# Features laid as one row per partition, and middle tiles rounded in halves, in a graph diffusion kernel

**Trace summary.** How to read it: one execution, slowest core, us unless ns; L and a number is a source line. 1 busy time by engine, 2 the same in 40 slices (tenths; PEclk the granted TensorE clock), 3 DMA queues, 4 the chain that set the end, 5 groups by cost and what they waited for, 6 DMA issues and landing times.

```text
span 376.3 us, 4297 instructions
## 1 busy us (share of the span) xinstructions
PE 363.3 (97%) x1615; PEld 296.3 (79%) x1615; DVE 326.5 (87%) x297; ACT 269.6 (72%) x210; POOL 0.7 (0%) x6
## 2 busy tenths in 40 slices
PE   7899899999999999999999999999999999999992
PEld 5578578888888888888888888888888888888881
DVE  3788788889999997987979799898989989899883
ACT  4776777787898976868777786776867668676730
POOL 0000000000000000000000000000000000000000
PEclk9999999999999999999999999999999999999998
DMA  7999999999999999999999989999999999999700
GB/s 239 405 398 397 412 408 403 417 411 420 421 424 420 410 388 421 339 394 360 373 413 347 415 334 340 428 323 425 370 392 415 365 422 341 423 388 395 297 28 28
DMA packets 26148, 138.71 MB, mean 369 GB/s; under 512 B 2832, under 2 KB 6928, under 8 KB 11280
## 3 DMA queue, kind: packets, MB, share of 16 engines
q1 hardware_dynamic: 26128, 138.44, 92.9%
HBM read 136.33 MB, written 2.10 MB: 368 GB/s over the span
## 4 chain that ended last, share of the span: by engine, by line
PE 84%; DMA 9%; DVE 3%; ACT 1%; SPq 1%; issue 1%; DVEq 0%
PE ps_acc L357 28%; PE ps_acc L346 27%; PE ps_acc L349 27%; DMA raw<-in_a_wide 9%; DVE a_lo L260 2%; PE ps_turn L338 2%; ACT a_hi L191 1%; SPq L165 1%; DVE rows L301 0%; SPq L149 0%; DVE stat L287 0%; DVE rows L280 0%; DVE x_lo L252 0%; ACT sums L199 0%; DVE mean_var L293 0%
## 5 line engine op out<-in xcount | busy, mean ns | idle before, releaser
L260 DVE TENSOR_TENSOR a_lo<-raw,a_hi 128x2048 fp32r<-128x2048 f32 (+2 forms) x142 | 290.2, 2077 | 38.5 <-ACT a_hi L191 37.9
L191 ACT ACTIVATE a_hi<-raw 128x2048 fp32r<-128x2048 f32 (+2 forms) x142 | 245.4, 1749 | 53.4 <-PE ps_acc L349 27.9
L346 PE MATMUL ps_acc<-a_hi,x_hi 128*128 128x512 f32 x256 | 101.6, 397 | 4.2 <-ACT a_hi L191 3.9
L346 PE MATMUL ps_acc<-a_hi,y_hi 128*128 128x512 f32 x256 | 100.4, 392 | 0.0
L349 PE MATMUL ps_acc<-a_hi,x_lo 128*128 128x512 f32 x256 | 99.8, 390 | 0.0
L349 PE MATMUL ps_acc<-a_hi,y_lo 128*128 128x512 f32 x256 | 99.7, 389 | 0.0
L357 PE MATMUL ps_acc<-a_lo,x_hi 128*128 128x512 f32 x256 | 69.3, 391 | 0.3 <-DVE a_lo L260 0.2
L357 PE MATMUL ps_acc<-a_lo,y_hi 128*128 128x512 f32 x256 | 68.5, 389 | 0.0
L346 PEld LDWEIGHTS ps_acc<-a_hi,x_hi 128*128 128x128 f32 x256 | 48.1, 188 | 18.0 <-ACT a_hi L191 4.7
L357 PEld LDWEIGHTS ps_acc<-a_lo,x_hi 128*128 128x128 f32 x256 | 47.5, 188 | 11.8 <-DVE a_lo L260 2.2
L357 PEld LDWEIGHTS ps_acc<-a_lo,y_hi 128*128 128x128 f32 x256 | 48.0, 188 | 10.1
(11 more groups left out here) (18 smaller groups left out, 32.7 us busy)
## 6 DMA issues: line engine op xcount, KB each, us to landing
raw<-in_a_rows SPq DMA_DIRECT2D x64, 1024.0 KB, 8.3
raw<-in_a_cols SPq DMA_DIRECT2D x32, 1024.0 KB, 7.8
raw<-in_a_wide SPq DMA_DIRECT2D x20, 1024.0 KB, 12.4
raw<-in_a_wide SPq DMA_DIRECT2D x22, 512.0 KB, 11.7
out<-rows SPq DMA_DIRECT2D x8, 256.0 KB, 7.8
x_raw<-in_x SPq DMA_DIRECT2D x7, 256.0 KB, 13.1
raw<-in_a_wide SPq DMA_DIRECT2D x4, 256.0 KB, 3.8
x_raw<-in_x SPq DMA_DIRECT2D x1, 192.0 KB, 5.5
```

The source lines that it names most:

```text
L191: nc.scalar.activation(a_hi[:, u % SPLIT, cols(u, h)], raw[:, u % RAW, cols(u, h)], ACT.Copy)\
L260: nc.vector.tensor_tensor(a_lo[:, u % SPLIT, cols(u, h)], raw[:, u % RAW, cols(u, h)], a_hi[:, u % SPLIT, cols(u, h)].bitcast(F32), ALU.su ...
L346: nc.tensor.matmul(acc, side_hi[:, tile], part, start=k == 0, stop=False)
```

**Timings so far.**

- time, median of 3 runs: 377.76 us (377.59 to 378.23)
- profiled execution: 378.08 us, span 376.3 us
- TensorE busy: 363.3 us (97%), granted clock 0.996
- VectorE busy: 326.5 us (87%)
- ScalarE busy: 269.6 us (72%)
- 0 to 60 us: TensorE busy: 54.78 us
- 60 to 80 us: TensorE busy, DMA: 20.00 us, 406 GB/s
- 200 to 376 us: TensorE busy, DMA: 169.36 us, 341 GB/s
- `a_hi` L191 in a_wide, 128x1024 and 128x2048: 1.06 and 1.92 us
- `a_lo` L260 in a_wide, 128x1024 and 128x2048: 1.23 and 2.29 us
- `x_hi` L183 and `x_lo` L252, 128x512: 0.61 and 0.69 us
- four matmuls of `a_lo`, L357: 0.91 us

**Task.**

```
def _L0_gnn_ref(x, evals, evecs, t):
    t_eff = jnp.clip(t[0], 1e-08, None)
    x_spec = jnp.einsum('nk,nc->kc', evecs, x)      # evecs = adj, 4096 x 4096; x is 4096 x 128
    coefs = jnp.exp(-evals * t_eff)[:, None]
    out = jnp.einsum('nk,kc->nc', evecs, coefs * x_spec)
    return out
x = _layernorm(x + _L0_gnn_ref(x, L0_gnn_evals, adj, L0_gnn_t), axis=-1)
```

**Change tried.** The host lays x as 128 rows, one for each partition, with the 32 tiles side by side, so that a piece of x is one run of bytes in each partition instead of one run of 512 bytes for each tile. The first piece is issued by ScalarE ahead of its first rounding, no longer by SyncE. The pieces end at tiles 1, 4, 8, 12, 16, 24 and 32 (before: 1, 4, 8, ... 32 in steps of 4), and each is issued after unit u where u + 2 is the first tile that uses it (before: one unit sooner). Units 12 to 23 are still loaded whole, but rounded, subtracted and multiplied in two halves.

```diff
-X_ENDS = [0, 1, *range(4, TILES + 1, 4)]
+HALVED = 24
+X_ENDS = [0, 1, 4, 8, 12, 16, 24, 32]
...
+        def steps(u):
+
+            return 2 if FINE <= u < HALVED else pieces(u)
+
+        def span(u, h):
+
+            return slice(h * UNIT // steps(u), (h + 1) * UNIT // steps(u))
+
...
         def made(u, h=None):
 
-            return sum(pieces(v) for v in range(u)) + (pieces(u) if h is None else h + 1)
+            return sum(steps(v) for v in range(u)) + (steps(u) if h is None else h + 1)
...
             def load_x(n):
-                sp.dma_start(x_raw[:, x_cols(n)].rearrange("p (m c) -> p m c", c=C),
-                             x[X_ENDS[n] * P:X_ENDS[n + 1] * P, :].rearrange("(m p) c -> p m c", p=P))\
-                    .then_inc(x_loaded[n], 16)
+                sp.dma_start(x_raw[:, x_cols(n)], x[:, x_cols(n)]).then_inc(x_loaded[n], 16)
...
-            load_x(0)
...
-                elif u % T == 1 and u // T + 2 < len(X_ENDS) - 1:
-                    load_x(u // T + 2)
+                elif u + 2 in X_ENDS[2:-1]:
+                    load_x(X_ENDS.index(u + 2))
...
             def round_unit(u):
-                for h in range(pieces(u)):
-                    act.wait_ge(raw_loaded[u % RAW][h], 16 * loads(u, h))
+                for h in range(steps(u)):
+                    if h < pieces(u):
+                        act.wait_ge(raw_loaded[u % RAW][h], 16 * loads(u, h))
...
-                    nc.scalar.activation(a_hi[:, u % SPLIT, cols(u, h)], raw[:, u % RAW, cols(u, h)], ACT.Copy)\
+                    nc.scalar.activation(a_hi[:, u % SPLIT, span(u, h)], raw[:, u % RAW, span(u, h)], ACT.Copy)\
                         .then_inc(hi_ready, 1)
...
+            act.dma_start(x_raw[:, x_cols(0)], x[:, x_cols(0)]).then_inc(x_loaded[0], 16)
             round_x(0)
...
-                elif u % T == T - 1 and u + 1 < TILES:
+                elif u + 1 in X_ENDS[2:-1]:
                     round_x(x_piece(u + 1))
...
-                for h in range(1, pieces(u)):
+                for h in range(1, steps(u)):
                     hi_products(u, h)
                     lo_products(u, h - 1)
-                lo_products(u, pieces(u) - 1)
+                lo_products(u, steps(u) - 1)
...
-        "x": np.ascontiguousarray(x),
+        "x": np.ascontiguousarray(x.reshape(TILES, P, C).transpose(1, 0, 2).reshape(P, TILES * C)),
```

More of the change, by code:

```diff
@@ L259, in low_unit @@
                         dve.wait_ge(lo_used, u - SPLIT + 1)
-                    nc.vector.tensor_tensor(a_lo[:, u % SPLIT, cols(u, h)], raw[:, u % RAW, cols(u, h)],
-                                            a_hi[:, u % SPLIT, cols(u, h)].bitcast(F32), ALU.subtract)\
+                    nc.vector.tensor_tensor(a_lo[:, u % SPLIT, span(u, h)], raw[:, u % RAW, span(u, h)],
+                                            a_hi[:, u % SPLIT, span(u, h)].bitcast(F32), ALU.subtract)\
                         .then_inc(lo_ready, 1)
@@ L342, in hi_products @@
                 pe.wait_ge(hi_ready, made(u, h))
-                for i in range(cols(u, h).start // W, cols(u, h).stop // W):
+                for i in range(span(u, h).start // W, span(u, h).stop // W):
                     acc, k, side_hi, side_lo = operands(u, i)
@@ L349, in hi_products @@
                     mm = nc.tensor.matmul(acc, side_lo[:, tile], part, start=False, stop=False)
-                if h == pieces(u) - 1:
+                if h == steps(u) - 1:
                     mm.then_inc(hi_used, 1)
```

**Effect.** The kernel needs nearly the same time, 0.43% less.

The changed kernel takes 376.38 us (median of 6, 375.74 to 376.61) for 377.77 before (377.59 to 378.23): a ratio of 0.9957, 95% interval 0.9945 to 0.9969. Between the medians 1.39 us are gone; the ratio is not their quotient (0.9963), and by it the gain is 1.6 us. The profiled execution is the fastest of the six, 375.74 us with a span of 373.9 us; that of before, with 378.08 us, lay above its median.

The account below looks back on a forecast made before the run. Transfers of a_wide were taken to bound the kernel until about 53 us, TensorE after; three terms summed to up to 1.9 us by tile 15, capped at 1.0 to 1.3, giving 376.6 us, range 375.8 to 377.5.

Parts of the forecast that it names:

- a cap on their sum: 512 KB pieces of x ahead of tiles 15 and 23, whole roundings from tile 24: gain held to 1.0 to 1.3 us.
- the frame: Transfers of a_wide bound the kernel until about 53 us, then TensorE; gains by 53 us move the end unless asked back.
- the layout: Long rows for x in the stream of loads: 0.1 to 0.2 us saved per piece, some 0.6 by tile 14.
- the sooner issue: At the start, ScalarE issues x's first piece, so SyncE's stream of loads can start about 0.4 us sooner.
- the halves: Half roundings take 0.85 us off TensorE's 1.12 us idle before tile 12 and shrink tile 14's wait of about 0.4.
- The strongest way to the other side: Halves and a 1.2 us subtraction of x fill VectorE; tiles 15 to 24 stall, 378.6 us; slower given 0.05.

**Why the prediction was right in its time and where its steps were wrong.**

The forecast was 376.6 us, a gain of 1.2 us out of three terms with a cap on their sum; measured were 376.38 us and a gain of 1.39 us (ratio 0.9957, 0.9945 to 0.9969). The direction and the frame were right. Of the terms, the layout was sized too small, at 0.1 to 0.2 us a piece for 0.23 to 0.26; the sooner issue is there in the stream but not resolved in the time; the halves brought what was forecast and lost part of it again, as forecast. By tile 15 the lead over the kernel before was to be up to 1.9 us, and it was 2.82 (low products at 52.76 us for 55.58) between the two traces.

**The main cause is the layout of x.** With x laid as one row per partition alone, and everything else as before, the ratio was 0.9979 (0.9968 to 0.9990; 376.84 us beside 377.95), half or more of the whole gain: 0.8 us of 1.6 by the ratios, 1.1 of 1.4 by the medians. With the whole change in the old layout it was 0.9992 (0.9984 to 1.0001). And with the kernel before given runs of 256 bytes instead of 512 the time rose, to a ratio of 1.0064 (1.0039 to 1.0088; 380.48 us beside 378.29). Between 30 and 80 us the transfers moved 394 GB/s in runs of 256 bytes, 407 in each of the three kernels with runs of 512, and 417 or 418 in each of the four with one run per partition and piece. The last tile of the left half, which stands behind all of x in the queue, was rounded from 95.64, 93.49 and 91.42 us: 2.15 us lost and 2.07 us won for eight times 256 KB, about 0.26 us each. These are single traces. They keep the sixteen increments that a load adds to its semaphore, and a load is complete only with the last, which strays; by the mean of the sixteen it is 2.02 us lost and 1.86 won (94.17, 92.15 and 90.29 us), 0.23 to 0.25 each. The forecast took 0.1 to 0.2 us a piece and 0.6 by tile 14; in this pair of traces tile 14 was rounded 1.72 us sooner with the layout alone (46.71 for 48.43). The low guess came from looking at one gap, 3.34 us between two roundings, and subtracting 2.6 us for a plain load. A plain load takes 2.49 us where no x is about (in the trace after, 73.44 to 75.92 is 2.48), and in the kernel before the load ahead of the piece was slowed as well: 5.89 us for two loads and a piece, against 5.64.

The Trainium skill, DMA: Bandwidth & Descriptors, section Why small descriptors are slow (HBM only), says that on trn2 a packet takes one cycle for each 32 bytes and a fixed 3 on top. The direction agrees. An estimate by that figure: 16 + 3 cycles for 512 bytes and 64 + 3 for 2,048 are 19/16 and 67/64 of the pure time, which for 256 KB, as a quarter of 2.49 us, gives 0.09 us saved a piece; the pair of gaps above shows 0.25. The same page of the Trainium skill, section Specifications, names 512 bytes as the least size for full rate; here the stretch moved 407 GB/s with x in runs of 512 bytes and 417 with it in long ones, and the measurement decides.

**ScalarE's issue of the first piece made the stream sooner, but the time does not resolve it.** The forecast was 0.4 us from SyncE's free slot. SyncE did issue the first load at 0.74 us and not at 1.18. With the piece put back on SyncE the ratio was 0.9955 (0.9938 to 0.9972) for 0.9957: no gain is seen, and one of 0.4 us is not excluded. The roundings at the start hide it. ScalarE rounds in order, x first, and the 64 KB of x now landed beside the loads: its rounding began at 3.86 us for 2.52, the first one of a_wide at 4.07 for 4.01, and tile 1 was rounded from 9.03 us, with SyncE's issue from 9.04. But a rounding waits for the last of the sixteen increments of its load. In the first 10 us the transfers moved 286 GB/s, and 253 with the piece back on SyncE, about 0.3 MB less; at tile 31 the mean of the sixteen was 89.70 us and 90.32. The step that a sooner issue is a sooner stream therefore held in these two traces, where it was worth about 0.6 us. What the step left out is that the kernel follows the last of sixteen increments, and that this one strayed by 0.5 to 1.5 us from one execution to another. In the Trainium skill, the same page, section Issuing engines are not separate DMA queues, it stands that transfers of all issuers run on the same 16 engines and that a second issuer saves only sequencer time; the trace agrees as far as the issue went out 0.44 us sooner.

**The halves do what was forecast and are asked back.** TensorE's wait ahead of tile 12 fell from 1.12 to 0.44 us, and with the halves alone to 0.21. Alone they made tile 14 0.75 us sooner and gave a ratio of 0.9996 (0.9987 to 1.0005): at tile 26 TensorE stood where it had stood (85.78 for 85.68), since those loads landed no sooner and were rounded whole. On top of the other parts they were worth 1.35 us between two traces at tile 23 (its low products at 74.60 us for 75.95), of which 0.80 were left at tile 31 (96.91 for 97.71). Between the medians they are worth 0.22 us (376.38 and 376.60), by the ratios 0.4 us, a difference that the intervals do not resolve.

**The cap is real, but stands higher.** Larger pieces of x and, from tile 24 on, whole roundings were to cap the gain at 1.0 to 1.3 us. The lead over the kernel before did fall at both places: from 3.19 us at tile 14 to 2.82 at tile 15, behind the first piece of 512 KB, and from 2.90 at tile 23 to 2.50 at tile 24 and 2.37 at tile 31. The chain of waits enters TensorE only at tile 24. The cap there is what tile 24 was sooner, 75.19 - 73.44 = 1.75 us, and the slack that it had before: its subtraction ended at 79.54 us, 0.70 us ahead of its low products. The forecast had sized the cap by a stream of 2.6 us a tile, which is 2.49 once x is behind, and named no slack. That the median gain of 1.39 us lies next to the 1.2 us forecast is in part luck, since too small a layout term and too low a cap went together. The 2.37 us are the lead between two single traces, the fastest of six and one above its median, so how high the cap stands in a usual execution is not shown.

**The strongest way to the other side did not come.** VectorE was busy 45.40 us of 50 from 30 to 80 us (42.36 before), the subtraction of 512 KB of x took 1.2 us, and from tile 16 to tile 23 TensorE's low products follow each other in steps of 2.72 us (55.56 to 74.60 in seven steps), so it never waited for VectorE there. The wait just ahead of that stretch, 0.23 us at tile 15, was for ScalarE's rounding behind the larger piece of x.

Open is what the places and the number of the pieces do to the time by themselves. All of the change to x had 0.9967 (0.9955 to 0.9979) and the layout alone 0.9979 (0.9968 to 0.9990): the intervals overlap, and the two differ in the pieces and in who issues the first. The stream shows nothing of the pieces: with SyncE's first issue in both, the mean of tile 31's increments was 90.32 us with the new pieces and the halves, and 90.29 with the old pieces.

**What to carry to other kernels.**

Where a stream of transfers bounds the start and the matmuls bound the rest, a microsecond in the stream is a microsecond in the end, and the small operand threaded through it deserves a look at its packets: 2 MB beside 32 MB, in 512-byte runs, cost about 2 us of 90 between single traces. A finer grain behind the landing shortens one wait, but it is kept only if the loads that follow, too, land early enough for the coarse grain that comes next; so look for the next tight tile before counting it. Moving an issue to an idle engine made the stream sooner by more than the issue time here, and yet neither the first roundings nor the median showed it; so read the bytes moved, and more than one trace, before calling such a move worth something or nothing.

**What the runs showed of the hardware.**

Short packets had a price of their own, at 512 bytes too. With the layout alone 26,148 - 23,204 = 2,944 packets fewer saved 2.07 us by the last tile of the left half, with runs of 256 bytes 30,244 - 26,148 = 4,096 more cost 2.15 us, and in the changed kernel 26,117 - 22,917 = 3,200 fewer than in the old layout saved 1.70 us (90.84 for 92.54). If all of it is a price for each packet, which is not shown, since number and length changed together, that is an estimate of 8 to 11 ns for a packet on its engine, over 16 transfer engines.

A load was as late as the last of its sixteen increments, and one of them could fall behind alone and stay behind. Two neighbours that stand 1.95 us apart in one trace (a half tile, with 256 KB of x) stood 3.42 us apart in another, and 1.96 became 2.49 elsewhere. In the first case the transfers went on at 416 GB/s (420 in the other trace), while the last increment went from 0.6 to 2.1 us behind the first at one load and the other fifteen kept their places. One trace of each kernel can therefore be off by 0.5 to 1.5 us from some tile on. What holds such an increment up no run shows.

A small piece issued beside large loads landed later than one issued ahead of them: the 64 KB of x took 3.0 to 3.2 us from issue to landing when ScalarE issued it beside SyncE's loads, and 1.8 to 2.0 us when SyncE issued it ahead of them.
